# Layer 1's norm in a two-layer graph network: variance plus epsilon and minus mean made by GpSimd in place of VectorE

**Profiler page.** The page is one execution under the profiler, slowest core; times in us unless marked ns, Lnnn a source line. Parts: engine busy times, 40 slices in busy tenths (PEclk is TensorE's granted clock), DMA queues, the critical chain, the costliest instruction groups (busy, mean ns, idle before and its releaser), DMA issues. The chain is left out here.

```text
span 3611.5 us, 58116 instructions
## 1 busy us (share of the span) xinstructions
PE 2674.0 (74%) x15606; PEld 2311.8 (64%) x15606; DVE 2735.6 (76%) x7459; ACT 1120.2 (31%) x2425; POOL 2591.9 (72%) x2565
## 2 busy tenths in 40 slices
PE   5877760565663999999999967777777777777774
PEld 3444440333332999999999957766776767776663
DVE  7999971677775999999999758676767666666664
ACT  3444430111112666666666501111111111111111
POOL 3777776777753777777777367777777777777775
PEclk9888875555555999999999989888888888888886
DMA  4444442454544888888888643333333333333330
GB/s 122 113 108 111 113 95 43 103 111 106 114 95 137 244 260 251 255 258 256 253 256 253 182 127 109 98 97 97 96 97 99 99 99 97 98 98 97 96 96 31
DMA packets 467670, 493.83 MB, mean 137 GB/s; under 512 B 91392, under 2 KB 348705, under 8 KB 467378
## 3 DMA queue, kind: packets, MB, share of 16 engines
q0 software_dynamic: 87808, 173.73, 20.4%
q1 hardware_dynamic: 210354, 212.90, 19.6%
q10 hardware_dynamic: 169344, 105.19, 9.5%
HBM read 290.41 MB, written 210.64 MB: 139 GB/s over the span
## 5 line engine op out<-in xcount | busy, mean ns | idle before, releaser
L1359 PE MATMUL e_psK<-WE,e_kTm 128*128 128x128 f32 x6272 | 861.6, 308 | 0.4 <-DVE e_prod L1168 0.4
L1359 PEld LDWEIGHTS e_psK<-WE,e_kTm 128*128 128x128 f32 x6272 | 854.7, 224 | 3.7 <-issue 0.8
L955 POOL DMA_INDIRECT n_t<-scratch_T,n_idx x392 | 570.4, 1455 | 229.9 <-issue 166.9
L1162 DVE SCALAR_TENSOR_TENSOR e_kTm<-e_et,e_psT 128x512 f32<-128x512 int32 x784 | 476.8, 679 | 112.2 <-PE e_psT L1349 111.7
L1021 PE MATMUL n_psQ<-WN_hi,n_hi 128*128 128x384 f32 x1568 | 537.9, 343 | 30.0 <-DVE n_lo L944 28.8
L1021 PE MATMUL n_psQ<-WN_lo,n_hi 128*128 128x384 f32 x1568 | 527.8, 337 | 0.0
L1021 PE MATMUL n_psQ<-WN_hi,n_lo 128*128 128x384 f32 x1568 | 527.8, 337 | 0.0
L1133 POOL DMA_INDIRECT e_kv<-scratch_KV,scol x392 | 376.8, 961 | 163.7 <-issue 119.1
L372 POOL DMA_INDIRECT ecol<-scratch_AD,dcol x392 | 380.7, 971 | 150.1 <-issue 114.8
L1142 POOL DMA_INDIRECT out<-e_mean,sidx x392 | 390.4, 996 | 134.4 <-issue 109.0
L541 POOL DMA_INDIRECT e_srow<-scratch_HA,scol x392 | 372.0, 949 | 135.3 <-issue 121.3
(11 more groups left out here) (227 smaller groups left out, 4765.4 us busy)
## 6 DMA issues: line engine op xcount, KB each, us to landing
n_x<-in_x SPq DMA_DIRECT2D x196, 256.0 KB
scratch_KV<-n_qkv ACTq DMA_DIRECT2D x98, 512.0 KB
scratch_HA<-n_rows ACTq DMA_DIRECT2D x98, 264.0 KB
scratch_T<-e_out SPq DMA_DIRECT2D x98, 264.0 KB
n_ha<-scratch_HA SPq DMA_DIRECT2D x98, 264.0 KB
n_nt<-in_nt_flat SPq DMA_DIRECT2D x98, 256.0 KB
out<-n_x SPq DMA_DIRECT2D x98, 256.0 KB
scratch_QX<-n_x SPq DMA_DIRECT2D x98, 256.0 KB
```

What stands on the lines that cost most here:

```text
L955: pool.indirect_dma_start(t0[b.slot(4)][:, g, :], None, d["T0"][:, :], bass.IndirectOffsetOnAxis(ap=idx[b.slot(4)][:, g:g + 1], axis=0)).t ...
L1162: dve.scalar_tensor_tensor(out=kTm[n % 2][:, t, :], in0=et[n % 2][:, :], scalar=float(t), in1=psT[n % 2][:, :], op0=ALU.is_equal, op1=ALU. ...
L1359: mm = pe.matmul(psK[:, g, :], kTm[n % 2][:, t, g * P:(g + 1) * P], keep["WE"][:, t, :], start=(t == 0), stop=(t == ETYPES - 1))
```

**Timings so far.**

| what | value |
|---|---|
| median of 3 runs | 3612.21 us (3611.45 to 3612.68) |
| the profiled execution | 3613.36 us, span 3611.5 us |
| TensorE busy | 2674.0 us (74%) |
| VectorE busy | 2735.6 us (76%) |
| GpSimd busy | 2591.9 us (72%) |
| ScalarE busy | 1120.2 us (31%) |
| 1700 to 1800 us, inside the stage | TensorE 97.11, VectorE 93.74, GpSimd 77.72, ScalarE 66.61 us busy |
| granted clock there | 1.00 |

**Computes.**

```python
def _layernorm(x, axis=-1, eps=1e-05):
    m = jnp.mean(x, axis=axis, keepdims=True)
    v = jnp.var(x, axis=axis, keepdims=True)
    return (x - m) / jnp.sqrt(v + eps)

h = jnp.maximum(_layernorm(x, axis=-1), 0.0)
x = x + _L0_gnn_ref(h, edge_index, ...)
h = jnp.maximum(_layernorm(x, axis=-1), 0.0)
x = x + _L1_gnn_ref(h, edge_index, edge_type_8, node_type_4, ...)   # Q, K, V = h @ W[type of the node]
```

**Patch.** For each batch, the two small operations that add epsilon to the variance and negate the mean (128 partitions by 4 values each) go from VectorE's residual step to the head of GpSimd's scaling step. GpSimd now waits for the four aggregates of the batch, and VectorE waits, before it overwrites a buffer of moments, for the bias of the batch four earlier.

```diff
                     wait(dve, x1_done, b, apart=turns)
+                    wait(dve, nmr_done, b.before(4), apart=turns)
                     layer_norm_stats(dve, b, x1[four], stats[four], mv[four], stat_done, mv_done, turns)
-                    wait(dve, mv_done, b, G)
-                    dve.tensor_scalar(rstd[four][:, 0, :], mv[four][:, :, 1], 1e-5, None, ALU.add).then_inc(var_done[0], 1)
-                    dve.tensor_scalar(nmr[four][:, 0, :], mv[four][:, :, 0], -1.0, None, ALU.mult).then_inc(var_done[0], 1)
...
                     wait(pool, h_done, b.before(4), G, apart=turns)
+                    wait(pool, mv_done, b, G, apart=turns)
+                    pool.tensor_scalar(rstd[four][:, 0, :], mv[four][:, :, 1], 1e-5, None, ALU.add).then_inc(var_done[0], 1)
+                    pool.tensor_scalar(nmr[four][:, 0, :], mv[four][:, :, 0], -1.0, None, ALU.mult).then_inc(var_done[0], 1)
                     wait(pool, var_done, b, 2, apart=turns)
```

**Predicted.** VectorE was taken to bound the 98-batch stage, TensorE close behind. Freed 0.18 to 0.32 us less 0.05 left 0.13 to 0.27 a batch, 13 to 26 us in all; taking 16 gave 3596 us, range 3584 to 3610.

**Effect.** About level: a run takes 0.41% more time than it did.

The kernel after took 3628.08 us (median of 5 runs, 3624.47 to 3631.63) against 3612.21 us before; the ratio is 1.0041, with a 95% interval of 1.0029 to 1.0053. It is slower by 15.9 us, and the prediction said 3596 us.

A forecast was written before the change was run, and what follows sets the result against it.

The forecast's parts named there:

- VectorE sets the period, with TensorE close behind: In the 98-batch stage finishing layer 0 and projecting for layer 1, VectorE sets the period; TensorE is about 0.3 us behind.
- The two operations are worth 0.18 to 0.32 us a batch: On VectorE between the aggregate's end and the first mask: removing the two small operations frees 0.18 to 0.32 us a batch.
- the forecast 13 to 26: Gain in us over 98 batches, from 0.13 to 0.27 us a batch left after the new wait; 16 was taken.
- The new wait costs about 0.05 us: On VectorE, the new wait for the old bias may cost some 0.05 us a batch, an estimate.
- A later start of GpSimd's gathers would be swallowed: On GpSimd, gathers begin about 0.5 us later, swallowed because VectorE's low part seems to hold the 2.48 us first gather.
- The strongest way to the other side: Full GpSimd doesn't swallow the delay, gathers land late, VectorE's first product waits: about 3641 us; chance of slower 0.08.
- The longer chain to ScalarE's normalised rows finds slack: The chain to ScalarE's normalised rows gets longer, but a batch of 9.2 us leaves slack.

**Why the prediction was wrong.**

The main cause of the measured outcome, 3628.1 us in place of 3612.2: the removal is worth what was forecast, and two costs that came with it are together larger. Taken alone, the removal saved 22.8 us (3590.1 us, with the two operations on no engine), the new wait on VectorE cost 14.2 us (3626.7 us with the wait alone), and the two operations on GpSimd cost 11.6 us with VectorE's program left alone (3624.1 us). GpSimd's part grows as VectorE gets faster: between the removal alone and the change without its new wait it is 3614.4 - 3590.1 = 24.3 us. The wait put on top of that adds 13.7 us (3628.1 less 3614.4). So the way from the kernel before to the kernel after is -22.8 + 24.3 + 13.7 = 15.2 us. By the way these steps are formed they must add up to the loss (15.9 us against the runs of the kernel before that were taken beside the kernel after), so they split it and don't confirm it.

**VectorE sets the period, with TensorE close behind: right.** A wait put into VectorE's program lengthened the period from 9.31 to 9.49 us. With the two operations gone and nothing added it fell to 9.06, where TensorE was busy 99.29 of 100 us and its waits for the low part fell from 24.1 to 5.6 us.

**The two operations are worth 0.18 to 0.32 us a batch: right.** It was 9.31 - 9.06 = 0.25 us, and the 22.8 us that came of it lie inside the forecast 13 to 26. With TensorE nearly full by then, little more could have come through.

**The new wait costs about 0.05 us: the first term that was mis-sized.** It cost 0.18 us a batch in a stretch without late gathers, 14.2 us in all. The residual's result has to come back before the statistics may start, and that gap was 0.16 us; a second wait with its count, placed behind the first in the same gap, made it 0.35. With that wait alone in the kernel, nothing had to be waited for: the trace puts all of the idle time there down to the residual, none to GpSimd's bias. With the wait taken out of the kernel after, the idle time there from 1200 to 2010 us fell back from 31.1 us to the 13.3 of before. No run separates the wait from the count that goes with it. The wait was not needed for order either, since the step already waits for the normalised rows of the batch four earlier, which are made after that bias.

**A later start of GpSimd's gathers would be swallowed: the step that failed.** GpSimd's two operations, which were to be swallowed, cost 11.6 us, and 24.3 with the faster VectorE. The long first gather, 2.48 to 3.08 us, was read as slack. It is a hold whose end VectorE sets. GpSimd's small operations show it too: in the kernel after, in the kernel after without its new wait, and in the kernel before with GpSimd's additional work, 85, 84 and 87 of them started under the low part, and all ended 0.05 to 0.92 us after the low part's end. Under the type masks the same operations kept their times, 0.20, 0.23 to 0.25 and 1.01 to 1.06 us. Such a hold swallows a delay only while the gather is the operation that stands under it. The two operations put 0.74 us in front of GpSimd's power (1708.33 to 1709.07), so the product stood there in place of the gather. The last gather's lead over VectorE's first product fell from about 4.3 to 3.8 us, and a small delay was enough to tip it. Once the power or an earlier operation was held, GpSimd's round came to 10.0 us against 9.2 to 9.3, and it fell back until VectorE waited 0.7 to 3.5 us for a gather. GpSimd's work alone was not too long: before VectorE's first low part the same round took 7.74 us.

That VectorE's low part holds GpSimd agrees with the Trainium skill, SBUF — State Buffer, section "Who interferes with whom": a VectorE instruction with both inputs in SBUF contends with a GpSimd instruction that reads SBUF, and one with at most one SBUF input outside the two-port modes does not. The low part has two inputs in SBUF, the masks one in SBUF and one in PSUM, and the trace agrees, with the 1.79 us of a product that took 0.20 elsewhere. The Trainium skill, Perfetto Trace Analysis, section "Optimizing Scalar/DVE Operations", warns that moving work from VectorE to GpSimd might not help because of that port; the outcome here agrees, 3624.1 us against 3612.5 for GpSimd's additional work alone. No run took the hold away, so its part is read from where the operations started and ended, not isolated.

**The strongest way to the other side was the right one in kind.** It said that gathers land late and VectorE's first product waits, 0.3 us in each batch, 3641 us. They did, but in some batches only, and by 0.2 to 3.5 us. Undisturbed batches stayed 0.11 us faster than before. The time on that side was nearer than the one forecast, and its chance of 0.08 was too low: GpSimd showed hardly any idle time, and nothing but the long gather spoke for slack.

**The longer chain to ScalarE's normalised rows finds slack: right.** From 1200 to 2010 us in the kernel after, ScalarE's normalised rows wait for no bias.

A trial that issued each batch's gathers one batch earlier, to take their lateness away, took 3698.3 us: ScalarE then waited 134.5 us for the bias, which stood behind four more gathers. With that the lateness moved from the gathers to the bias; the run does not tell what the late gathers alone cost.

What stays open is why the undisturbed pattern tips when it does. In the kernel after, both slides (at 1382 and 1866 us) follow a second gather that began 1.28 and 1.03 us after the end of the first, instead of 0.30. The kernel before shows such gaps at nearly the same times (1376.7 and 1860.7 us), but there they are 0.48 and 0.49 us, behind the held gather, and no slide follows. What makes the gaps, no run here shows.

**What to carry to other kernels.**

When work moves to an engine that is already full, price its whole round against the period it must keep, the time it is held by other engines included: a long operation at the end of a round is slack only if its end isn't set by someone else. A wait that is always fulfilled is not free on the engine that sets the period; it cost 14.2 us here, where taking the two small operations off gave 22.8. Compare the undisturbed period and the sum of rare long waits apart from each other: here the one got better while the total got worse.

**What the runs showed of the hardware that was not expected.**

- One more wait and its count between a VectorE instruction and the next that depends on it took 0.18 us a batch, from 0.16 to 0.35 us of idle time, though its semaphore had long arrived.
- A GpSimd operation on 128 x 4 values that starts under VectorE's 2.29 us subtraction of two SBUF tiles took up to 3.14 us instead of 1.04.
- A GpSimd operation that was held did not always end with that subtraction: some ended 0.05 us after it, others about 0.9 us after it.
- Where gathers came late, times scattered more: the change without its new wait ran from 3601.17 to 3619.98 us in ten runs, the removal alone from 3589.3 to 3592.04 in four. That the gathers are the reason is not shown.
